# Pixel averages moved from GpSimd to VectorE beside the gathers, and moments from accumulated sums

## The diff under test

- The averages of two by two pixels are made by VectorE, in the same slot in which they are used, for the first 29 bands (0 to 28); GpSimd makes those of bands 29 to 39, after the last gather.
- `measure` no longer takes `bn_stats` on VectorE. The residual accumulates the sum of its result (`accum_out`), and ScalarE squares the updated band shifted by the input's mean (`pivot`) and accumulates that sum; the squares themselves go to a scratch area. `norm_begin` makes mean and variance of the sums and now stands at the end of its slot.

```diff
--- before.py
+++ after.py
@@ -136,6 +136,8 @@
 FFN_SLOT = {40: 26, 41: 27, 42: 28, 44: 29, 45: 30, 47: 31, 49: 32, 51: 33, 54: 34, 55: 35, 57: 36, 58: 37, 60: 38, 61: 39}
 LIST = 2560
 
+POOL_DOWN = 29
+
 
 
 SHIFTS = [3 + 3 * (b % ZRING == 0 and b > 0) + 3 * (b % ZRING == ZRING - 1) + (b == 0) + (b == BANDS - 1) for b in range(BANDS)]
@@ -264,10 +266,11 @@
 
         zfull = raw[:, ZFULL:ZFULL + HP * W // 2].bitcast(F16)
 
-        stats = sb("stats", [P, CHUNKS * 6])
+        moments = sb("moments", [P, 2, 2, BANDS])
+        pivot = sb("pivot", [P, PAIRS])
         stats_a = sb("stats_a", [P, 16 * 6])
         b_mean = sb("b_mean", [P, 2])
-        svs = sb("svs", [P, 2, 28])
+        svs = sb("svs", [P, 2, 30])
         svr = sb("svr", [P, PAIRS, 4])
         cur = sb("cur", [P, 4])
         sa = sb("sa", [P, 24])
@@ -408,7 +411,7 @@
         gat_in = [sem(f"gat_in{k}") for k in range(2)]
         corners_ok = sem("corners_ok"); high_ok = sem("high_ok"); wtok_ok = sem("wtok_ok")
         w_ps = sem("w_ps"); w_sb = sem("w_sb")
-        conv_ps = sem("conv_ps"); x1_ok = sem("x1_ok")
+        conv_ps = sem("conv_ps"); x1_ok = sem("x1_ok"); sq_ok = sem("sq_ok")
         d_ok = sem("d_ok"); pool_own = sem("pool_own"); xd_ok = sem("xd_ok"); feat_ok = sem("feat_ok"); e_ok = sem("e_ok")
         m_ps = sem("m_ps"); m_sb = sem("m_sb")
         m_out = [sem(f"m_out{k}") for k in range(2)]
@@ -668,7 +671,7 @@
 
                 q, b = divmod(i, BANDS)
                 pool.wait_ge(x1_ok, AHEAD + i + 1)
-                pool.wait_ge(d_ok, AHEAD + i - BANDS + 2)
+                pool.wait_ge(d_ok, AHEAD + max(i - BANDS + 2, POOL_DOWN - 1))
                 img = band_of(xb[q], b).rearrange("p (n b) -> p n b", b=2)
                 own.link(nc.gpsimd.tensor_tensor(hsum[:, :], img[:, :, 0], img[:, :, 1], ALU.add))
                 hs = hsum[:, :].rearrange("p (h a w) -> p h a w", a=2, w=W // 2)
@@ -705,7 +708,6 @@
                         pool.indirect_dma_start(gat[:, u, t, im, :], None, (tables[q] if q > 0 else x_rows_d)[:, :],
                                                 bass.IndirectOffsetOnAxis(ap=idx_i[:, b * TILES + t, im:im + 1], axis=0))\
                             .then_inc(gat_in[u], 16)
-                downsamples(n)
             for s in range(LAST, END_SLOT):
                 downsamples(s)
 
@@ -780,6 +782,7 @@
                 u = n % 2
                 act.wait_ge(corners_ok, n + 1)
                 act.wait_ge(w_ps, AHEAD + n)
+                act.wait_ge(sq_ok, max(n - 2, 0))
                 nc.scalar.activation(wsplit[:, :, :, 0, :].rearrange("p t i c -> p (t i) c"),
                                      gat[:, u].rearrange("p t i (k c) -> p (t i) k c", k=2)[:, :, 0, 0:C],
                                      ACT.Copy).then_inc(high_ok, 1)
@@ -829,6 +832,15 @@
                 else:
                     act.wait_ge(m_out[i % 2], AHEAD + 16 * 3 * (i // 2))
                 nc.scalar.activation(sums_of(i).rearrange("p (k n) -> p k n", k=2), ps[0:96, bank:bank + 2, 0:CPX], ACT.Copy).then_inc(m_sb, 2)
+
+            def measure(n):
+
+                q, b = divmod(n, BANDS)
+                act.wait_ge(norm_a, q + 1)
+                act.wait_ge(x1_ok, AHEAD + n + 1)
+                act.wait_ge(sq_ok, n)
+                nc.scalar.activation(split_w[:, 0:BPX] if n < LAST - 2 else zmoved[:, 0:BPX].bitcast(BF16), band_of(xb[q], b), ACT.Square, bias=pivot[:, q:q + 1],
+                                     accum_out=moments[:, q % 2, 1, b:b + 1]).then_inc(sq_ok, 1)
 
             def relu(i, k):
 
@@ -941,7 +953,7 @@
 
             rsqrt_seed(sa[:, 4:5], sa[:, 5:6], sa[:, 6:7], ln_in_a, ln_out_a, 1)
             for s in range(FIRST_SLOT, LAST):
-                n, a, a1 = inside_all(s), table_bands(s), table_bands(s + 1)
+                n, a, a1, r = inside_all(s), table_bands(s), table_bands(s + 1), inside_all(s - 2)
                 norm, norm_in = pair_at(NORM_STEPS, s), NORM_IN_SLOT.get(s)
                 for m in sums_bands(s):
                     relu(m, 0)
@@ -982,6 +994,8 @@
                     exponents(pair_at(SPECIAL_STEPS, s, 1))
                 if norm is not None:
                     seed(norm, 1)
+                if r is not None:
+                    measure(r)
                 for i in sums_bands(s + 1):
                     features(i)
                 for i in ffn_bands(s + 1):
@@ -1001,6 +1015,7 @@
                     for k in range(2):
                         relu(TAIL, k)
                         pixel_sums(TAIL, k)
+                        measure(LAST - 2 + k)
                 else:
                     for i in sums_bands(s - 1):
                         if i > TAIL:
@@ -1071,6 +1086,7 @@
             def input_norm_end(q):
 
                 refine(sa, sa[:, 4:5], sa[:, 6:7], sa[:, 7:8], ln_out_a, q + 1)
+                link(nc.vector.tensor_scalar(pivot[:, q:q + 1], sa[:, 0:1], -1.0, None, ALU.mult))
                 nc.vector.scalar_tensor_tensor(out=sa[:, 8:9], in0=sa[:, 2:3], scalar=-1.0, in1=sa[:, 7:8],
                                                op0=ALU.mult, op1=ALU.mult).then_inc(norm_a, 1)
 
@@ -1223,22 +1239,18 @@
                     v.wait_ge(x_in[q][k], 16)
                 xs = band_of(xb[q % XBUFS], b).rearrange("p (k n) -> p k n", k=2)
                 nc.vector.scalar_tensor_tensor(out=xs, in0=ps[:, CONV:CONV + 2, 0:CPX], scalar=conv_scale[:, 2:3], in1=xs,
-                                               op0=ALU.mult, op1=ALU.add).then_inc(x1_ok, 1)
-
-            def measure(n):
-
-                q, b = n // BANDS, n % BANDS
-                x = xb[q % XBUFS]
-                v.wait_ge(x1_ok, AHEAD + n + 1)
-                for k in range(2):
-                    ins = nc.vector.bn_stats(stats[:, (b * 2 + k) * 6:(b * 2 + k + 1) * 6], chunk_of(x, b, k))
-                if b == BANDS - 1:
-                    link(ins)
+                                               op0=ALU.mult, op1=ALU.add, accum_out=moments[:, q % 2, 0, b:b + 1]).then_inc(x1_ok, 1)
 
             def norm_begin(q):
 
                 sv = svs[:, q % 2]
-                link(nc.vector.bn_aggr(sv[:, 0:2], stats[:, :]))
+                v.wait_ge(x1_ok, AHEAD + BANDS * (q + 1))
+                v.wait_ge(sq_ok, BANDS * (q + 1))
+                link(nc.vector.tensor_reduce(sv[:, 0:2], moments[:, q % 2], AX.X, ALU.add))
+                link(nc.vector.tensor_scalar(sv[:, 0:2], sv[:, 0:2], 1.0 / PX, None, ALU.mult))
+                link(nc.vector.tensor_tensor(sv[:, 28:29], sv[:, 0:1], pivot[:, q:q + 1], ALU.add))
+                link(nc.vector.tensor_tensor(sv[:, 28:29], sv[:, 28:29], sv[:, 28:29], ALU.mult))
+                link(nc.vector.tensor_tensor(sv[:, 1:2], sv[:, 1:2], sv[:, 28:29], ALU.subtract))
                 link(nc.vector.tensor_tensor(sv[:, 0:1], sv[:, 0:1], b_conv, ALU.add))
                 nc.vector.tensor_copy(sv[:, 18:20], sv[:, 0:2]).then_inc(grp_in, 1)
 
@@ -1271,6 +1283,20 @@
 
                 v.wait_ge(gain_ps, q + 1)
                 nc.vector.tensor_scalar(b1_gain[:, q % 2, :], ps[:, FFN:FFN + 2, 0], b1, None, ALU.add).then_inc(bias_ok, 1)
+
+            def downsample(i):
+
+                q, b = divmod(i, BANDS)
+                img = band_of(xb[q], b).rearrange("p (n b) -> p n b", b=2)
+                link(nc.vector.tensor_tensor(hsum[:, :], img[:, :, 0], img[:, :, 1], ALU.add))
+                hs = hsum[:, :].rearrange("p (h a w) -> p h a w", a=2, w=W // 2)
+                rows = xd[:, b * (BAND // 2) + 1:(b + 1) * (BAND // 2) + 1, :]
+                link(nc.vector.tensor_tensor(rows[:, :, 1:41], hs[:, :, 0, :], hs[:, :, 1, :], ALU.add))
+                link(nc.vector.tensor_copy(rows[:, :, 0:42:41], rows[:, :, 1:41:39]))
+                if b == 0:
+                    link(nc.vector.tensor_copy(xd[:, 0, :], xd[:, 1, :]))
+                if b == BANDS - 1:
+                    link(nc.vector.tensor_copy(xd[:, 41, :], xd[:, 40, :]))
 
             def difference(i):
 
@@ -1535,7 +1561,14 @@
             setup_rest()
             def both_differences(i):
 
-                v.wait_ge(xd_ok, i + (1 if i % BANDS == BANDS - 1 else 2))
+                made = i + (1 if i % BANDS == BANDS - 1 else 2)
+                if made <= POOL_DOWN:
+                    if i % BANDS == 0:
+                        downsample(i)
+                    if i % BANDS < BANDS - 1:
+                        downsample(i + 1)
+                else:
+                    v.wait_ge(xd_ok, made - POOL_DOWN)
                 difference(i)
 
             def at_begin(s):
@@ -1612,10 +1645,6 @@
                         low_sums(i)
                 for m in ffn_bands(s):
                     output(m, 1)
-                if r is not None:
-                    measure(r)
-                    if r % BANDS == BANDS - 1:
-                        norm_begin(r // BANDS)
                 if pair_at(SPECIAL_STEPS, s, 1) is not None:
                     ranks(pair_at(SPECIAL_STEPS, s, 1), link)
```

(4 more changed lines are left out.)

## The program it belongs to

```python
# layer 1: x = x + conv(warp(_gn(x)))
off = conv2d(x, w_off, b_off).reshape(n, 2, K * K, h, w).mean(axis=2)
warped = grid_sample_bilinear(x, gx, gy)          # gathers of four neighbours
x1 = x0 + conv2d(warped, w_conv, b_conv)
# layer 2, on _gn(x1)
xd = x.reshape(B, C, H // 2, 2, W // 2, 2).mean(axis=(3, 5))
xu = _linear_interp_1d(_linear_interp_1d(xd, H, 2), W, 3)
df = jnp.abs(x - xu).sum(axis=1, keepdims=True)   # leads to a count k per pixel
output = (weighted sum of the k most similar of 3x3 neighbours)
nx = group_norm(x, 32 groups) * gamma + beta      # mean and variance of each group
enhanced = output + nx
y = x1 + enhanced + w2 @ relu(w1 @ enhanced + b1) + b2
```

## Baseline

| what | value |
|---|---|
| time, 3 runs | median 1152.9 us (1152.25 to 1159.96) |
| profiled execution | 1149.55 us, span 1147.3 us |
| PE busy | 727.3 us (63%) |
| VectorE (DVE) busy | 725.8 us (63%) |
| ScalarE (ACT) busy | 447.2 us (39%) |
| GpSimd (POOL) busy | 514.8 us (45%) |
| granted TensorE clock | 0.75 of full speed |

### Profiler output for the unedited kernel

The page is one execution under the profiler, slowest core; times in us unless marked ns, Lnnn a source line. Parts: engine busy times, 40 slices in busy tenths (PEclk is TensorE's granted clock), DMA queues, the critical chain, the costliest instruction groups (busy, mean ns, idle before and its releaser), DMA issues. The chain is left out here.

```text
span 1147.3 us, 16739 instructions
## 1 busy us (share of the span) xinstructions
PE 727.3 (63%) x5635; PEld 423.9 (37%) x5635; DVE 725.8 (63%) x1575; ACT 447.2 (39%) x825; POOL 514.8 (45%) x546
## 2 busy tenths in 40 slices
PE   1524457676769879677766675756754885557633
PEld 1313334353435445344433343433322462223313
DVE  4746466775659877657658566665675976764523
ACT  1323242341216456344533344233422464375320
POOL 5062555566577866754754364363647410000000
PEclk9856677788778788778877787767866887677655
DMA  7134654442656443633533322122322001001100
GB/s 266 27 101 97 172 149 120 124 125 85 178 162 162 130 132 105 169 92 87 156 104 87 88 78 82 61 72 65 96 71 71 14 25 32 27 17 32 51 25 3
DMA packets 151482, 107.27 MB, mean 93 GB/s; under 512 B 130533, under 2 KB 130933, under 8 KB 151397
## 3 DMA queue, kind: packets, MB, share of 16 engines
q1 hardware_dynamic: 128090, 50.05, 17.0%
q0 software_dynamic: 19776, 55.73, 16.5%
q10 hardware_dynamic: 3532, 0.43, 0.2%
HBM read 67.45 MB, written 34.16 MB: 89 GB/s over the span
## 5 line engine op out<-in xcount | busy, mean ns | idle before, releaser
L705 POOL DMA_INDIRECT gat<-table,idx_i x300 | 315.5, 1052 | 254.1 <-DVE wsplit L1216 170.4
L1774 PE MATMUL ps<-wring,conv_lhs 128*64 128x320 f16 (+1 forms) x2880 | 294.8, 350 | 54.2 <-issue 53.1
L1774 PEld LDWEIGHTS ps<-wring,conv_lhs 128*64 128x64 f16 x2880 | 190.5, 127 | 167.9 <-issue 119.7
L840 ACT ACTIVATE hid<-ps,b_gain 128x320 f32<-128x320 f32 x160 | 74.9, 522 | 250.6 <-issue 183.5
L705 POOL DMA_INDIRECT gat<-x_rows,idx_i x100 | 106.8, 1068 | 130.3 <-DVE wsplit L1216 57.9
L1192 DVE TENSOR_TENSOR gat<-gat,wgt 128x1280 f32<-128x1280 f32 x80 | 119.9, 1498 | 10.7 <-issue 5.0
L783 ACT ACTIVATE wsplit<-gat 128x640 f16<-128x640 f32 x40 | 29.4, 736 | 212.5 <-DVE gat L1207 101.7
L1807 PE MATMUL ps<-d_band,cst 128*32 128x320 f32 x108 | 50.4, 552 | 71.2 <-DVE kmap_px L1335 18.2
L1788 PE MATMUL ps<-x_all,w_gain 64*128 64x320 f32 x320 | 82.1, 577 | 7.3 <-issue 4.0
L1150 DVE SCALAR_TENSOR_TENSOR pos<-ps,cst 128x10 f32<-128x10 f32 x80 | 9.7, 163 | 115.4 <-remote 102.1
L1797 PE MATMUL ps<-hid,w_lhs 128*64 128x320 f32 x320 | 71.6, 530 | 14.0 <-DVE e_band L1300 8.1
(11 more groups left out here) (350 smaller groups left out, 1296.5 us busy)
## 6 DMA issues: line engine op xcount, KB each, us to landing
table<-tok SPq DMA_DIRECT2D x120, 160.0 KB
y<-e_band SPq DMA_DIRECT2D x34, 320.0 KB
x_all<-x SPq DMA_DIRECT2D x12, 800.0 KB, 7.7
gat<-table,idx_i POOLq DMA_INDIRECT x300
x_all<-x POOLq DMA_DIRECT2D x4, 800.0 KB, 8.4
zmoved<-zband SPq DMA_DIRECT2D x60, 35.0 KB
y<-wring SPq DMA_DIRECT2D x6, 320.0 KB, 2.2
gat<-x_rows,idx_i POOLq DMA_INDIRECT x100
```

Of the source, the lines that this page charges most:

```text
L705: pool.indirect_dma_start(gat[:, u, t, im, :], None, (tables[q] if q > 0 else x_rows_d)[:, :], bass.IndirectOffsetOnAxis(ap=idx_i[:, b * T ...
L840: ins = nc.scalar.activation(hid[:, k, im, :], ps[:, hidden_bank(i, k) + im, 0:CPX], ACT.Relu, bias=b1_gain[:, q % 2, im:im + 1])
L1774: ins = nc.tensor.matmul(ps[im * C:(im + 1) * C, CONV + k, lo * W:hi * W], conv_lhs[:, a, t, :], wring[:, im, first - 1 + dy + lo:first - ...
```

## Forecast, written ahead of the run

The prediction took a loop through the gathers, only partly on VectorE, as the bound. With 3 and 2 us saved and 0.5, 1 and 1 added, 1152.9 us fell by 2.5 to 1150.4 us, range 1138 to 1160.

## Measured

New time over old: 1.0224, so slower.

| | before | changed |
|---|---|---|
| median of 10 runs each | 1155.1 us (1150.7 to 1160.0) | 1181.8 us (1175.4 to 1197.0) |
| profiled execution, span | 1147.3 us | 1178.3 us |
| VectorE busy | 725.8 us | 722.6 us |
| ScalarE busy | 447.2 us | 480.6 us |
| GpSimd busy | 514.8 us | 454.8 us |

The changed kernel is slower: ratio 1.0224, 95% interval 1.0189 to 1.0259, so 22 to 30 us. VectorE is busy 3 us less, and yet the span is 31 us longer.

The account below looks back on a forecast made before the run.

Parts of the forecast that it names:

- The loop through the gathers sets the pace.: Where the change acts, a loop through the gathers, released by VectorE's split of the warped band, bounds the time.
- One slot with 6.9 us of idle VectorE ahead of the positions stands for all.: In slots 2 to 12 most of 0.9 us saved falls into VectorE's 6.92 us idle; 0.3 us a slot, 3 us together.
- Averages and bn_stats nearly cancel on VectorE.: In slots 14 to 41, averages of nearly 1.0 us each nearly cancel two removed statistics of 0.48 us a band.
- The square on ScalarE costs 0.5 us over the run.: A 0.91 us square a band after the ring copy, ahead of features TensorE wants only next slot: 0.5 us added.
- GpSimd's saved 1.5 us a slot is worth 2 us.: GpSimd's next gathers mostly waited for the split anyhow; 2 us saved for the few slots without that wait.
- The accumulation costs 0.03 us a band, the norm 1 us for the last pair.: The residual's accumulation on the loop adds 1 us at 0.03 us each; the last norm's longer start adds 1 us.
- The strongest way to slower: Residual's second result costs 0.2 us 40 times, averages hold TensorE 0.4 us in 28 slots: 1172 us; over 1% slower 0.13.
- The range of 1138 to 1160 us.: Whole kernel's forecast range around 1150.4 us; within 1% of before was given 0.67.

## Looking back

### Why the prediction was wrong

**The main cause.** The loss comes through TensorE's work during the bursts of gathers, and the prediction's sum had no term for it. While GpSimd issues the ten gathers of a band, for some 13 us, TensorE can fall into a crawl. Call the time from one split of a warped band on VectorE to the next a slot. In slot 5 of the changed kernel the 36 matmuls of half a convolution took from 193.9 us to beyond 204, where before they took 2.65 us, and VectorE got the offsets, from which it makes the positions, about 10 us after their record's end. The traces show where the time went: of slots 2 to 20 the kernel before got through five in 11.6 to 15.5 us, the changed kernel through none in less than 17, and that is 30 us of the 31. What shows that the loss runs through the bursts: with half the gathers left out, the changed kernel took 963.5 us and the kernel before 964.7, a ratio of 0.999 in place of 1.0224; in the kernel before the pauses between the convolution's matmuls fell from 53 to 12 us, and VectorE's idle time ahead of the positions from 115 to 25 us. How about 1 us of work a slot, moved on VectorE and on ScalarE, takes the short slots away is not shown.

Point by point:

- *The loop through the gathers sets the pace.* Right. With 5 gathers a band in place of 10, the kernel before fell from 1131 to 965 us on the same chip.
- *One slot with 6.9 us of idle VectorE ahead of the positions stands for all.* This step failed first. The idle time was read as slack that swallows what VectorE is freed of, and the typical slot stood for all. It was VectorE waiting for TensorE's offsets, whose matmuls came in bits during the burst, and it is absent in slot 5 of the kernel before, which takes 12.9 us: from 192 to 195 us of it VectorE is busy for 2.90 of 3.00 us. So a microsecond in a short slot need not be free.
- *Averages and bn_stats nearly cancel on VectorE.* As busy time they did, 30 against 35 us. As time of the kernel they did not: the averages alone cost a ratio of 1.0168 (1.0068 to 1.0267). 0.9 us more bn_stats a slot, with nothing else changed, cost 1.0271 (1.0178 to 1.0364). Whether taking bn_stats away pays back is open: with the averages back on GpSimd, the new moments cost 1.006 by the medians without bn_stats and 1.013 with them kept, and the difference lies within the scatter of the runs. So adding costs, and that removing pays back is not shown.
- *The square on ScalarE costs 0.5 us over the run.* Failed. Alone it cost a ratio of 1.0152 (1.007 to 1.0233), about 10 us by the medians, in place of 0.5. With half the gathers the whole change, the square included, cost nothing.
- *GpSimd's saved 1.5 us a slot is worth 2 us.* No gain shows: the gathers from the table waited 80 us more for the split instead (334.2 against 254.1).
- *The accumulation costs 0.03 us a band, the norm 1 us for the last pair.* Under-sized, but small: the 0.03 us stood on no row, and the extra read took 82 ns, 3.3 us in all. After the last split the changed kernel took 4.2 us more (238.5 against 234.3), and 4.3 more with half the gathers too (240.2 against 235.9). In that stretch two averages of 1.1 us stand in line, and VectorE waits 2.11 us for the last square:

```profile
957.54 0.17 DVE L1249 TENSOR_REDUCE svs<-moments 128x2 f32<-128x20 f32 x1 [2.11 <-ACT zmoved L842]
```

- *The strongest way to slower: 0.2 us for the second result and 0.4 us of TensorE held up by averages ahead of the outputs, 1172 us.* The direction came true, the mechanism did not: the second result cost 0.08 us, and with the averages at the end of the slot before, behind the outputs, the kernel still was 2.1% slower than before by the medians.
- *The range of 1138 to 1160 us.* Too narrow upward. The kernel before alone ran from 1144 to 1179 us on another chip, a scatter as wide as the effect that was to be forecast.

**The clock.** The granted clock was lower in a stretch where TensorE paused more: 0.70 from 140 to 325 us in the changed kernel, 0.78 before, and, in kernels with half the gathers, 0.90 for the changed one and 0.89 for the one before. The Trainium skill, "TensorE: Matmul & The Clock Gate", section "What's actually happening", says that "the default state is throttled, and activity releases the throttle", which agrees with these numbers. But the clock does not explain a crawl: at half clock (1.2 GHz; 0.50 granted from 188 to 191 us in the kernel before) 36 matmuls took 4.3 us, and the crawl of over 10 us was at a mean of 0.88.

**The ends of TensorE's records.** The Trainium skill, "Perfetto Trace Analysis", section "Summary: the profiler window per engine type", has the end of a TensorE record as an estimate. The trace agrees: in slot 5 of the changed kernel the offsets' record ends at 193.16 us, and VectorE, whose next instruction needs them, starts at 202.88.

**What stays open.** What stops TensorE in a burst, and what decides whether a slot is short, is not settled. No wait in the profile and no clock accounts for it, in slot 5 of the changed kernel no instruction was fetched from 193 to 204 us, and GpSimd's issuing was not told apart from the data that lands. That the phase of the work against the burst decides is an inference: slots 1 to 12 took 233.3 us with 0.9 us more of VectorE a slot and 231.3 and 233.7 us with 0.9 us less, and 215.2 to 221.3 us in five traces without either. Against it stands that slots 13 to 20 took 145.4 us with that 0.9 us more, where the kernel before took 144.2. With the square alone, and with bn_stats kept beside the new moments, the traces even show fewer pauses of TensorE than before, so how these two kernels lose is open. One trace of each kernel was taken, on more than one chip, and their stretches scatter by several us.

### What to carry to other kernels

Before an idle time is counted as slack, look at how long the same loop takes in all its turns: if some turns are much shorter, a change can cost time by making those long, and a typical long turn tells nothing of that. Where an engine shows gaps inside a group of like instructions with nothing that ended them, look at what else is in progress, and cut that in half in both kernels: if the change becomes free, its cost in the full kernel goes through that other work, and not through the busy time of its instructions alone. And a tuned overlap of this kind deserves a wide range upward, since the square, priced at 0.5 us for the run, cost about 10, and a change that left VectorE's busy time 3 us shorter cost 22 to 30.

### What was not expected of the hardware

- TensorE issued 41 matmuls in 11 us at a granted clock of 0.88 while eight indirect gathers were issued, against 47 in 3 us in the same slot of the kernel before, also during a burst.
- Halving the number of gathers cut the kernel by 15% (1131 to 965 us) and the spread of its runs from 2.4% to 0.2%. Why is not shown.
- `accum_out` adds an instruction of its own: 82 ns on VectorE and 194 ns on ScalarE.
